# Attention block on one core: the last projection chunk finished in the next image, and a merged read of moved tiles

### What does this kernel compute?

```python
N, Cc, H, W = x.shape                      # 16, 512, 32, 32
S = H * W                                  # 1024
h = _group_norm(x, norm_w, norm_b)         # 32 groups
qkv = einsum('nchw,oc->nohw', h, qkv_w) + qkv_b[None, :, None, None]
q, k, v = split(qkv, 3, axis=1)            # each reshaped to N, 8, 64, S
attn = softmax(einsum('nhds,nhdt->nhst', q, k) * 64 ** -0.5, axis=-1)
out = einsum('nhst,nhdt->nhds', attn, v).reshape(N, Cc, H, W)
out = einsum('nchw,oc->nohw', out, proj_w) + proj_b[None, :, None, None]
return out + x
```

### What does the change do?

Each image's last projection chunk (step 63) was added by VectorE at the end of step 63 and stored by SyncE at the end of the image, which then waited for both stores. Now the sum lies in step 0 of the next image and the store in its step 1; the wait on the stores is gone, and the bank's owner is carried from one image to the next. A projection sum that falls in a step of the form 4j + 2 goes to the step's beginning. The cast of channel block 2 to h_hi goes from step 41 to step 43. The two reads of 512 KB that bring moved probabilities back are one read of 1 MB with one semaphore.

```diff
@@ -61,7 +61,7 @@
 GN_MEAN_SLOT, GN_VAR_SLOT = 18, 28
 NORM_SLOTS = [31, 33, 35]
 LAST_NORM_SLOT = 42
-H_HI_AT = {40: (0,), 41: (1, 2), 43: (3,)}
+H_HI_AT = {40: (0,), 41: (1,), 43: (2, 3)}
 H_LO_AT = {41: (0, 1), 43: (2, 3)}
 X_SLOTS = {17: 2, 39: 3}
 A_HI_SLOTS = [0, 1, 3, 13]
@@ -311,7 +311,7 @@
         q_moved = [sem(f"q_moved{i}") for i in range(2)]
         x_in = [sem(f"x_in{i}") for i in range(KT)]
         p_out = [sem(f"p_out{i}") for i in range(2)]
-        pt_in = [sem(f"pt_in{h}") for h in range(2)]
+        pt_in = sem("pt_in")
         r_out = sem("r_out")
         r_in = sem("r_in")
         res_in = [sem(f"res_in{i}") for i in range(RES)]
@@ -477,9 +477,9 @@
 
             def read_turned(k):
 
-                for half in range(2):
-                    src = p_scr[k, half * QUADS:(half + 1) * QUADS].rearrange("j t q x f -> (j t) (q x f)")
-                    sp.dma_start(moved_half(pt_lo, half).bitcast(fp32), src).then_inc(pt_in[half], 16)
+                dst = pt_lo[:, 1].rearrange("p t s -> p (t s)").rearrange("p (h f) -> p h f", h=2)
+                src = p_scr[k].rearrange("(h j) t q x f -> (j t) h (q x f)", h=2)
+                sp.dma_start(dst.bitcast(fp32), src).then_inc(pt_in, 16)
 
             def res_use(m, c):
 
@@ -487,7 +487,7 @@
 
             def load_res(m, c):
                 s, uses = res_use(m, c)
-                if c >= RES:
+                if uses > 1:
                     sp.wait_ge(res_out[s], (uses - 1) * 16)
                 mt, half = c // 2, c % 2
                 sp.dma_start(res[:, s, :], x[m, mt * P128:(mt + 1) * P128, half * HALF:(half + 1) * HALF]
@@ -589,6 +589,8 @@
                             move_q(n * PAIRS + j[0], j[0] % 2, j[1] - 4)
                     if (c := proj_at(q - 2, has_prev, has_next)) is not None:
                         store_res(n - 1, c)
+                    if q == 1 and n > 1:
+                        store_res(n - 2, PROJ - 1)
                     if not has_next and (k := found(LAST_W_LOADS, q)) is not None:
                         load_last_w(WRING + k)
                     if not has_next and (k := found(LAST_RES_LOADS, q)) is not None:
@@ -607,10 +609,6 @@
                     if (c := proj_at(q + 1, has_prev, has_next)) is not None:
                         load_res(n - 1, c)
                 if has_prev and has_next:
-                    store_res(n - 1, PROJ - 1)
-                    results = n * (16 * PROJ // RES)
-                    for s in range(RES):
-                        sp.wait_ge(res_out[s], results)
                     load_after(blocks.index(("proj", KT - 1)))
 
             over_images(sp, body)
@@ -775,7 +773,6 @@
                 transpose_v(0, piece)
 
             def body(n, has_prev, has_next):
-                fill_free[0] = None
                 o_free[0] = (v_lo_done, (n * PAIRS + 1) * PIECES)
                 blocks = block_list(has_prev, has_next)
                 for q in range(PAIRS * TILES):
@@ -862,7 +859,7 @@
 
             def moved_hi(P, k, half):
 
-                act.wait_ge(pt_in[half], 16 * (P * TURNED // 2 + k + 1))
+                act.wait_ge(pt_in, 16 * (P * TURNED // 2 + k + 1))
                 nc.scalar.copy(moved_half(pt_hi, half), moved_half(pt_lo, half).bitcast(fp32)).then_inc(moved_hi_done, 1)
 
             def qkv32(P, p, c, bank=ps_f[:], count=None):
@@ -1162,6 +1159,8 @@
                     P = n * PAIRS + p
                     if i == TILES - 1:
                         recip(P, p % 2)
+                    if i % 4 == 2 and (c := proj_at(q - 1, has_prev, has_next)) is not None:
+                        proj_out(n - 1, c)
                     if i % 4 == 2:
                         turn_tile(P, i + 1)
                     if i + 2 < TILES:
@@ -1172,6 +1171,8 @@
                         turn_tile(P, i + 1)
                     if not by_moves(i):
                         pt_lo_tile(P, i)
+                    if q == 0 and n > 1:
+                        proj_out(n - 2, PROJ - 1)
 
                     j = vt_at(q - 1, has_next)
                     if j is not None:
@@ -1191,7 +1192,7 @@
                         r_copy(P - 1)
                     if j is not None:
                         v_lo(n * PAIRS + j[0], j[0] % 2, j[1])
-                    if (c := proj_at(q - 1, has_prev, has_next)) is not None:
+                    if i % 4 != 2 and (c := proj_at(q - 1, has_prev, has_next)) is not None:
                         proj_out(n - 1, c)
                     if has_next:
                         if (k := found(STAT_SLOTS, q)) is not None:
@@ -1207,8 +1208,6 @@
                             h32_tile(n + 1, k)
                     if not has_prev and (k := found(PREP_SLOTS, q - 1)) is not None:
                         w_lo(WSTAGE + k)
-                    if q == PAIRS * TILES - 1 and (c := proj_at(q, has_prev, has_next)) is not None:
-                        proj_out(n - 1, c)
 
             over_images(dve, body)
             last_pair = PAIRS * N_IMG - 1
```

### What did one profiled run look like?

How to read it: one execution, slowest core, us unless ns; L and a number is a source line. 1 busy time by engine, 2 the same in 40 slices (tenths; PEclk the granted TensorE clock), 3 DMA queues, 4 the chain that set the end, 5 groups by cost and what they waited for, 6 DMA issues and landing times.

```text
span 3995.8 us, 65306 instructions
## 1 busy us (share of the span) xinstructions
PE 3909.0 (98%) x23168; PEld 3392.4 (85%) x23168; DVE 3023.8 (76%) x3908; ACT 2909.3 (73%) x4898; POOL 2907.3 (73%) x1865
## 2 busy tenths in 40 slices
PE   6999999999999999999999999999999999999998
PEld 5878888888888888888888888888888888888887
DVE  6777777777777777777777777777877777777775
ACT  5677777777777777777777777777777777777775
POOL 3677877677776777767777777777777777677773
PEclk9999999999999999999999999999999999999999
DMA  7778787887887878787877778878778787787786
GB/s 238 227 214 238 223 252 229 236 240 226 250 235 232 243 230 243 232 239 235 230 240 234 238 234 238 245 230 248 224 235 251 221 252 236 230 241 227 228 228 215
DMA packets 798868, 937.80 MB, mean 235 GB/s; under 512 B 62928, under 2 KB 596688, under 8 KB 798544
## 3 DMA queue, kind: packets, MB, share of 16 engines
q1 hardware_dynamic: 798544, 933.63, 79.2%
HBM read 521.81 MB, written 310.90 MB: 208 GB/s over the span
## 4 chain that ended last, share of the span: by engine, by line
PE 84%; DVE 5%; DMA 5%; ACT 3%; SPq 2%; issue 1%; POOL 0%; DVEq 0%; ACTq 0%; POOLq 0%
PE ps_f L657 29%; PE ps_o L749 22%; PE ps_s L728 21%; PE ps_t L712 10%; DVE nmax L1006 2%; DMA pt_lo<-p_scr 2%; DVE prob L1018 1%; PE ps_o L702 1%; DMA res<-x 1%; SPq L474 1%; DVE pt_lo L1012 1%; DMA p_scr<-prob 1%; ACT prob L853 1%; ACT h_hi L914 1%; DVE res L1103 0%
## 5 line engine op out<-in xcount | busy, mean ns | idle before, releaser
L1006 DVE TENSOR_REDUCE nmax<-ps_s 128x1 f32<-128x1024 f32 x1024 | 1242.1, 1213 | 740.0 <-PE ps_s L728 736.4
L1274 POOL TENSOR_TENSOR pt_lo<-pt_lo,pt_hi 128x1024 fp32r<-128x1024 f32 x512 | 1233.2, 2409 | 549.7 <-ACT pt_hi L866 522.4
L853 ACT ACTIVATE prob<-ps_s,nmax 128x1024 f32<-128x1024 f32 x1024 | 1146.4, 1120 | 196.2 <-DVE nmax L1006 166.7
L728 PE MATMUL ps_s<-K,Q 128*128 128x512 f32 x4096 | 1148.9, 402 | 14.9 <-ACT prob L853 13.3
L749 PE MATMUL ps_o<-pt_hi,V 128*128 128x256 f32 x4096 | 1045.1, 293 | 25.8 <-DVE V L1023 13.4
L657 PE MATMUL ps_f<-h_hi,w_ring 128*128 128x512 f32 x3024 | 1012.0, 396 | 0.0
L749 PE MATMUL ps_o<-pt_lo,V 128*128 128x256 f32 x4096 | 1011.1, 284 | 0.0
L861 ACT CAST pt_hi<-ps_t 128x512 fp32r<-128x512 f32 x1024 | 551.6, 590 | 590.1 <-PE ps_t L712 588.1
L728 PEld LDWEIGHTS ps_s<-K,Q 128*128 128x128 f32 x4096 | 733.0, 189 | 152.2 <-ACT prob L853 22.7
L749 PEld LDWEIGHTS ps_o<-pt_hi,V 128*128 128x128 f32 x4096 | 781.3, 191 | 89.1 <-DVE V L1023 51.5
L749 PEld LDWEIGHTS ps_o<-pt_lo,V 128*128 128x128 f32 x4096 | 786.6, 192 | 2.5
(11 more groups left out here) (104 smaller groups left out, 3343.0 us busy)
## 6 DMA issues: line engine op xcount, KB each, us to landing
p_scr<-prob SPq DMA_DIRECT2D x2048, 128.0 KB, 2.8
pt_lo<-p_scr SPq DMA_DIRECT2D x512, 512.0 KB, 4.3
w_ring<-w_scr SPq DMA_DIRECT2D x251, 512.0 KB, 4.8
K<-K SPq DMA_DIRECT2D x256, 256.0 KB, 5.0
x_t<-x SPq DMA_DIRECT2D x64, 512.0 KB, 5.0
Q<-kq SPq DMA_DIRECT2D x256, 128.0 KB, 2.4
R<-r_scr SPq DMA_DIRECT2D x128, 256.0 KB, 4.4
res<-x SPq DMA_DIRECT2D x120, 256.0 KB, 3.6
```

The lines of the kernel that those rows point to most:

```text
L728: last = nc.tensor.matmul(ps_s[:, i % 2, half * HALF:(half + 1) * HALF], Q[:, par, hd, t * P128:(t + 1) * P128], keys, start=(hl == 0), st ...
L853: nc.scalar.activation(prob[:, home(i), :], ps_s[:, i % 2, :], ACT.Exp, bias=nmax[:, i % 2:i % 2 + 1], accum_out=rsum[:, par, i:i + 1]).th ...
L1006: nc.vector.tensor_reduce(nmax[:, i % 2:i % 2 + 1], ps_s[:, i % 2, :], AX, ALU.max, negate=True).then_inc(max_done, 1)
L1274: nc.gpsimd.tensor_tensor(moved_half(pt_lo, half), moved_half(pt_lo, half).bitcast(fp32), moved_half(pt_hi, half).bitcast(fp32), ALU.subtr ...
```

### How fast was the old version?

| what | value |
|---|---|
| median of three runs | 3996.58 us |
| profiled execution, its own time | 3997.58 us |
| its span | 3995.8 us |
| granted clock of TensorE, mean | 0.997 |
| TensorE matmul busy | 3909.0 us (98%) |
| VectorE busy | 3023.8 us (76%) |
| ScalarE busy | 2909.3 us (73%) |
| GpSimd busy | 2907.3 us (73%) |
| packets of the DMA queue, share of 16 engines | 79.2% |

### Did it help?

The kernel needs nearly the same time, 0.22% more.

The changed kernel takes 4003.88 us (median of 13 runs, 3997.22 to 4017.0) against 3995.93 us for the kernel before (13 runs, 3989.96 to 4003.96). The ratio is 1.0022, with a 95% interval of 1.0011 to 1.0032: slower by about 9 us by the ratio.

What follows compares the result with a forecast made beforehand. TensorE was taken to bound the kernel, busy 991.42 of 1000 us. Of about 30 us idle time over fourteen images, 24 us was taken as won, the merged read giving some back: 3972 us, range 3952 to 4000.

Steps and rivals of the forecast that it cites:

- late sum and store: At the image's end: TensorE's waits of 1.53 and 1.15 us, most of 2.7 us per boundary expected to go.
- earlier sum and later cast around step 42: At step 42: TensorE's 0.83 us wait for the projection bank, 14 times, 11.5 us in all, taken away.
- given back by the merged read: At moved-tile reads: ScalarE casts neither half before both land, delaying an exponential up to 1.05 us, mostly unnoticed by TensorE.
- way to the other side: The 1.05 us delay reaches TensorE in one of five of 256 reads: 54 us lost, 4027 us; chance of slower 0.15.
- term that wins: TensorE's idle time at image ends and step 42: 49 us by one boundary, about 30 us by the middle windows.

### Why was the prediction wrong?

Forecast were 3972 us, faster by 24, from two terms: some 30 us won by the late sum and store (each image's last projection chunk finished in the next image) and by the earlier sum and later cast around step 42, and some 6 us given back by the merged read (one read of 1 MB for two of 512 KB that bring turned probabilities, the moved tiles, back from HBM). The time was 4004 us, slower by 9.

**The main cause is the merged read, which costs 34 to 43 us.** With two reads put back in the changed kernel it took 3964 us (ratio 0.9914 to the kernel before, against 1.0022 with one: 43 us); with the merged read alone in the kernel before, that one took 4035 us (1.0086: 34 us). Most of it is the wait for the whole: with two reads whose landings are both waited for ahead of the first cast, the kernel took 3997 us (0.9998), 34 us above the two reads with two waits. The data is not late in the median: all of it has landed 5.0 us behind the first issue with two reads, 5.1 us with one. But with two waits ScalarE casts the first half from 4.2 us (median) on, while the second is on its way. With one it starts at 5.1 us and has both casts, 2.0 us, still to do, so that it is free again at 7.1 us instead of 6.3. The next exponential stands behind these casts, and TensorE's next scores behind that.

**The step that failed is the size given to this term.** The forecast named the delay, up to 1.05 us, and said that TensorE mostly would not notice, since exponentials made it idle for only 13.3 us. That wait counts the exponentials that were late already; it says nothing of how close the others were to being late. The real delay of the casts was 0.86 us in the median and 2.2 us in the mean for the read of step 61 (14 middle images), whose casts the next image's first exponential stands behind. TensorE's idle time before scores, put down to exponentials, went from 13.3 to 27.0 us and that of its weight loads from 22.7 to 43.8; with two reads put back they were 7.1 and 13.8 us. The forecast's way to the other side, one of five delays reaching TensorE for 54 us, had the mechanism right and the price somewhat high against 34 to 43 us; it was taken for the less likely case.

**The term that wins was right, and came in full.** The forecast took 30 us, TensorE's idle time in the middle windows, as all that could be won. The late sum, the late store and the early sum alone, with two reads and the cast back, measured 3965 us, 35 us faster (0.9911, by its interval 29 to 42 us, so the 30 us are not refuted). With two reads and the later cast the middle windows hold 1.2 us of idle time in 1000, against 8.6 before. Step 43 became 1.1 us shorter, where 0.83 us of idle time had been read, and steps 1, 3 and 4 together 1.2 us per image, where 2.7 us had been read at one boundary. Part of what was won in step 43 thus lay in time counted as busy, and busy time is no measure of the work done: in the slower, changed kernel TensorE is busy for 994.27 of 1000 us, against 991.42 before, for 5908 matmuls instead of 5920.

**The later cast of h_hi, the high part of the next image's normed input, was credited with part of step 43's gain.** It had none: with two reads, the kernel took 3964 us with the cast late and 3965 us with it early. With the merged read it cost 10 us (4004 against 3996 us; 1.0022 against 0.9997). In the trace ScalarE, itself late with the moved tiles, then had two casts of h_hi ahead of its exponential and split, and VectorE and the transposes of step 45 waited for the split (VectorE 22.3 us in all, against 7.8 with the cast in step 41). Added up from the kernel before: 35 us won, 34 lost by the merged read, 10 more by the later cast on top of it, 9 slower.

The Trainium skill, "DMA: Bandwidth & Descriptors", section "Rules for kernel authors", asks for 1 MiB or more in a DMA for the most bandwidth. No run here measures that bandwidth; the larger transfer brought the data no earlier, 5.1 against 5.0 us. The Trainium skill, "Perfetto Trace Analysis", section "DMA Optimizations", says that smaller chunks may let some of a transfer start sooner and that splitting may let the overall task complete sooner if the DMA engines are generally idle. This case agrees with the sooner start, 4.2 against 5.1 us to the first cast, and the task completed sooner too, though the queue's packets took 79% of the 16 engines' span.

### What carries over to other kernels?

Ahead of merging two transfers, look at what their consumer does between the two landings: if it works on the first while the second is under way, the merge takes that overlap away, and whatever stands behind it in the consumer's program comes late. A small total of waits shows that little is late now; how much delay is free has to be read from how close the releaser came in the steps that did not wait. Time a change by work done per window or by step lengths, as a busy share can rise while the kernel slows.

### What had not been expected of the hardware

Two reads of 512 KB issued together, some 0.4 us apart, had landed 3.3 us (the first, median) and 5.0 us (the second) behind the first issue; one read of 1 MB had landed after 5.1 us. Both halves were cast 6.3 us behind the first issue with two reads and 7.1 us with one: the difference is the work done between the two landings.

Behind the last scores a small wait went with a second fall of the clock. In both kernels TensorE idled 3.14 us there for VectorE, and within 0.6 us of the end of that its granted clock fell to 0.50, the 1.2 GHz level. In the kernel before it was back at 1.00 when the last projection started (window, length, busy time and count of each engine, granted clock, DMA share, GB/s):

```profile
3960.00:3967.00 7.00, 5.21 (x32) 4.98 (x33) 2.43 (x5) 2.42 (x3) 4.74 (x2) 0.76 0.68 188
3967.00:3971.00 4.00, 4.00 (x21) 3.32 (x20) 0.71 (x2) 0.86 (x2) 0.00 (x0) 1.00 0.67 245
```

In the changed kernel TensorE then idled another 1.39 and 1.14 us for GpSimd's low part, its clock fell to 0.50 again, and the last projection started at that level:

```profile
3970.00:3976.30 6.30, 3.77 (x21) 3.38 (x21) 0.43 (x1) 0.96 (x2) 4.51 (x2) 0.77 0.26 67
3976.30:3980.40 4.10, 4.10 (x12) 3.27 (x12) 0.71 (x2) 0.36 (x1) 0.00 (x0) 0.50 0.63 194
```

Twelve matmuls in 4.10 us at the lower level stand there against 21 in 4.00 us, a part of the 4.6 us by which this end of the kernel grew. With two reads put back that end is 40.1 us long again, as in the kernel before. That the two added waits brought the second fall was not tested apart.
